# Attention inside a transformer block: two buffers for a key half, transposes behind the scores, query blocks last, exchange by DMA, and reciprocals spread through DRAM

## What was changed

Scores may now take the next group's first key half from its own buffer: kT has three blocks, two for the first half by the parity of the group and one for the second half, so the keys are split in mid-group and at tile 1 and 2 instead of at the boundary. Values are transposed half by half into a block of their own. TensorE issues the transposes of tile n-1 right behind the scores of n+1, the product with the values in three parts, and the query quarter last, except where the tile has a late output projection; early output projections use another block than PROJ. The rotary exchange is two DMAs on the one queue of SyncE instead of two ScalarE copies. Each unit's reciprocals, but the last's, are stored to DRAM and loaded back as a broadcast. Tiles with 640 keys compute 768 columns.

```diff
-            if width == 640:
-                return [(0, 320), (320, 640)], 320
-            return [(0, 512), (512, width)], 512
+            return [(0, QB), (QB, max(width, QB + NSMALL))]
...
+            def swap_halves(out, src, done):
+                sp.dma_start(out[0:64, :], src[64:128, :]).then_inc(done, 16)
+                sp.dma_start(out[64:128, :], src[0:64, :]).then_inc(done, 16)
...
+            for n in range(NT):
+                g, u, t, unit = place(n)
+                if t == 0 and u in (1, 2) and g + 1 < NKV:
+                    k_swap(g + 1, u - 1)
+                if t == 1 and unit:
+                    sp.wait_ge(recip_ready, unit)
+                    sp.dma_start(r_scratch[(unit - 1) % 2].rearrange("(t p) -> p t", p=P), row_recip[:, (unit - 1) % 2, :],
+                                 allow_slow_non_contiguous=True).then_inc(r_stored, 16)
+                if t == 1 and unit + 2 < NU:
+                    q_swap(unit + 2)
+                if t == 2 and unit:
+                    sp.wait_ge(r_stored, 16 * unit)
+                    if unit >= 3:
+                        sp.wait_ge(ctx_scaled, unit - 2)
+                    sp.dma_start(r_spread[:, (unit - 1) % 2, :], r_scratch[(unit - 1) % 2].partition_broadcast(P))\
+                        .then_inc(r_loaded, 16)
...
+                for number in LOAD_AT.get(n, ()):
+                    load_job(number)
...
+        def out_bank(n):
+            return KV_BANK[1] if n % TILES < TILES // 2 and n // TILES + 1 < NKV else PROJ
+
+        def pv_parts(n):
+            unit, t = n // TPB - 1, n % TPB
+            if unit < 0:
+                return []
+            half = TPB if unit % UNITS >= HPG else 2
+            first = 0 if unit % UNITS else 1
+            return {first: [(0, 0, 2 * half - 2)], 2: [(1, 0, half)], 3: [(1, half, 2 * half)]}.get(t, [])
...
             for n in range(NT):
                 g, u, t, unit = place(n)
-                boundary = n % TILES == TILES - 1
-                if not boundary:
+                if n + 1 < NT:
                     scores(n + 1)
+                if n:
+                    turn(n - 1)
                 w = unit + AHEAD_Q
-                if w < NU:
...
-                    quarter(PROJ, wq[w % HPG], w % UNITS // HPG, t, q_quarter)
...
-                if t in (1, 3) and unit:
-                    times_v(unit - 1, t // 2)
-                if (u, t) == (0, 3):
-                    turn_values(g)
-                if t == 1 and unit:
-                    turn_recips(unit - 1)
-                if t == 0 and n:
-                    turn(n - 1)
+                late_out = n in outs and out_bank(n) is PROJ
+                if w < NU and late_out:
+                    q_quarter_part(n)
+                for side, j0, j1 in pv_parts(n):
+                    times_v(unit - 1, side, j0, j1)
+                for q in kv_quarters(n):
+                    kv_quarter_part(g + 1, q)
+                if w < NU and not late_out:
+                    q_quarter_part(n)
+                if (u, t) in ((0, 3), (1, 1)):
+                    turn_values(g, u)
...
-                if t:
-                    turn(n - 1)
-                if boundary and g + 1 < NKV:
-                    scores(n + 1)
```

More of the change, by code:

```diff
@@ L71 @@
 AHEAD_Q = 3
-NQ, NO = HPG, HPG
+NO = HPG
 def first_tile(n):
@@ L148, in jobs_at, with job_at, load_tiles, kv_quarters @@
     return [(g + LATER[kind], kind, h) for kind, h in JOBS_AT.get(u, ()) if g + LATER[kind] < NKV]
+def job_at(n):
+    jobs, t = jobs_at(n // TILES, n // TPB % UNITS), n % TPB
+    return jobs[JOB_TILES.index(t)] if t in JOB_TILES and JOB_TILES.index(t) < len(jobs) else None
+JOB_TILE = {job_at(n): n for n in range(NT) if job_at(n)}
+MOD2_LOADS = {0: [(0, kt) for kt in range(KT)], 1: [(1, 0)], 2: [(1, 1)], 3: [(1, 2)], 4: [(1, 3)], 5: [(2, 0)],
+              6: [(2, 1)], 7: [(2, 2)], 8: [(2, 3)], 10: [(3, 0), (3, 1)], 11: [(3, 2)], 12: [(3, 3)]}
+def load_tiles():
+    at = {}
+    for number in range(10, len(JOBS_LIST)):
+        back = 1 if JOBS_LIST[number][1] == "O" and JOBS_LIST[number - 1][1] == "O" else 2
+        at.setdefault(JOB_TILE[JOBS_LIST[number - back]] + 1, []).append(number)
+    return at
+def kv_quarters(n):
+    g, at = n // TILES, n % TILES
+    if g + 1 == NKV or at >= NB * HPG * TPB // 2 - 1:
+        return []
+    return ([0] if at == 0 else []) + [at + 1]
 JOBS_LIST = all_jobs()
+LOAD_AT = load_tiles()
 CAST_RANK, FULL_RANK = {}, {}
@@ L391, in wait_used, with k_swap, q_swap @@
                     sp.wait_ge(w_cast, CAST_RANK[job] + 1)
+            def swap_halves(out, src, done):
+                sp.dma_start(out[0:64, :], src[64:128, :]).then_inc(done, 16)
+                sp.dma_start(out[64:128, :], src[0:64, :]).then_inc(done, 16)
+            def k_swap(g, half):
+                i = g * NB + half
+                sp.wait_ge(kv_sums, (g * 2 * NB + half + 1) * (KT - 1))
+                if i:
+                    sp.wait_ge(k_roped, i)
+                swap_halves(k_sined, k_raw[:, half, :], k_swapped)
+            def q_swap(w):
+                sp.wait_ge(q_sums, (w + 1) * (KT - 1))
+                if w:
+                    sp.wait_ge(q_roped, w)
+                swap_halves(sined, q_raw[:, w % 2, :], q_swapped)
             def load_x(b, loaded):
@@ L427, in _ @@
[L427 to L433, removed]
+            load_job(2)
+            load_job(3)
+            k_swap(0, 0)
+            load_job(4)
+            load_job(5)
+            q_swap(0)
@@ new lines, in _ @@
+            load_job(6)
+            k_swap(0, 1)
+            load_job(7)
+            q_swap(1)
+            load_job(8)
+            load_job(9)
+            for n in range(NT):
[14 more added lines that the diff above has]
+                        .then_inc(r_loaded, 16)
+                if g == NKV - 1:
+                    for j, kt in MOD2_LOADS.get(n % TILES, ()):
+                        if j:
+                            sp.wait_ge(mod2_sums, (j - 1) * KT + kt + 1)
+                        elif kt == 0:
+                            sp.wait_ge(scores_ready, TILES * (NKV - 1))
+                        load_mod2(j, kt)
+                for number in LOAD_AT.get(n, ()):
+                    load_job(number)
+                if n == NT - 2 * TPB:
+                    sp.wait_ge(mod2_steps, 13)
+                    sp.wait_ge(q_quarter, NU * KT)
+                    for i in range(TPB):
+                        sp.dma_start(x_first[i][:, :], x_dram[i * P:(i + 1) * P, :]).then_inc(x_first_loaded, 16)
@@ L540, in _ @@
                     q_lo_part(unit + 1)
[L541 to L544, removed]
+                if t == 2 and unit + 2 < NU:
+                    q_sin_part(unit + 2)
+                    q_add(unit + 2)
+                if t == 1 and u in (1, 2) and g + 1 < NKV:
+                    k_sin_part(g + 1, u - 1)
+                    k_add(g + 1, u - 1)
                 for w in split_slots(n):
                     ctx_lo_part(w)
[L547 to L557, removed]
+                job = job_at(n)
+                if job and job[1] == "O":
+                    wo_lo_part(job)
+                elif job:
+                    cast(job)
                 if g == NKV - 1:
@@ L625, in v_hi_part @@
                 act.copy(v_hi[:, half * TPB:(half + 1) * TPB, :].rearrange("p t d -> p (t d)"),
-                         turn_bank(("V", g, half))).then_inc(v_hi_done, 1)
+                         KV_BANK[1]).then_inc(v_hi_done, 1)
             def turn(n):
+                unit, t = n // TPB, n % TPB
+                if unit:
+                    act.wait_ge(side_done, 2 * unit - 1 + t // 2)
                 for c, (j0, nj) in enumerate(chunks_of(n)):
@@ L639, in r_copy @@
             def r_copy(unit):
-                act.wait_ge(r_turned, unit + 1)
-                if unit >= 2:
-                    act.wait_ge(ctx_scaled, unit - 1)
+                act.wait_ge(r_turned, 1)
+                act.wait_ge(ctx_scaled, unit - 1)
                 act.copy(r_spread[:, unit % 2, :], turn_bank(("R", unit, 0))).then_inc(r_copied, 1)
@@ L711, in _ @@
                     q_hi(unit + 1)
-                if t == 0:
-                    if unit + AHEAD_Q < NU:
-                        q_first_part(unit + AHEAD_Q, PROJ)
-                    if u < HPG and g + 1 < NKV:
-                        kv_first_part(g + 1, u, KV_BANK[0])
-                if t == 1 and unit:
-                    r_copy(unit - 1)
-                if t == 2 and unit + 2 < NU:
-                    k_before = (g + 1) * NB if u < 2 else (min(g + 1, NKV - 1) + 1) * NB - (1 if u == 2 and g + 1 < NKV else 0)
-                    q_swap(unit + 2, k_before)
-                if t == 3 and u in (1, 2) and g + 1 < NKV:
-                    k_swap(g + 1, u - 1, unit + 3)
+                if t == 1 and unit + AHEAD_Q < NU:
+                    q_first_part(unit + AHEAD_Q, PROJ)
+                for q in kv_quarters(n - 1) if n else []:
```

(126 more changed lines are left out.)

209 lines of the change are left out of this document (77 added, 132 removed).

## The computation

```python
h = layernorm(x) * (1 + ca) + sa
q, k, v = (dequant_matmul(h, w, s) for ...)            # w - 8, scaled in groups of 128 rows
q, k = apply_rope(q, cos, sin), apply_rope(k, cos, sin) # x * cos + rotate_half(x) * sin
k, v = repeat(k, 4), repeat(v, 4)
scores = where(causal, einsum('bhqd,bhkd->bhqk', q, k) / sqrt(128), min)
ctx = einsum('bhqk,bhkd->bhqd', softmax(scores), v)
x = x + ga * dequant_matmul(ctx, wo, so)
h = layernorm(x) * (1 + cb) + sb
x = x + gb * (silu(h @ Wg.T) * (h @ Wu.T)) @ Wd.T
```

## Where the time went without the edit

| What | Value |
|---|---|
| time, median of 3 | 1378.19 us (1376.61 to 1378.56) |
| the profiled execution, its own time | 1379.35 us |
| its span in the trace | 1377.6 us |
| TensorE busy (share of the span) | 1233.0 us (90%) |
| VectorE busy | 916.9 us (67%) |
| ScalarE busy | 703.9 us (51%) |
| GpSimd busy | 543.9 us (39%) |
| DMA, share of 16 engines | 12.8% |
| from 450 to 570 us: TensorE, VectorE busy | 109.88, 84.02 us of 120 |
| from 690 to 810 us: TensorE, VectorE busy | 110.93, 80.15 us of 120 |

### Its profile

The page is one execution under the profiler, slowest core; times in us unless marked ns, Lnnn a source line. Parts: engine busy times, 40 slices in busy tenths (PEclk is TensorE's granted clock), DMA queues, the critical chain, the costliest instruction groups (busy, mean ns, idle before and its releaser), DMA issues. The chain is left out here.

```text
span 1377.6 us, 19761 instructions
## 1 busy us (share of the span) xinstructions
PE 1233.0 (90%) x7100; PEld 1026.5 (75%) x7100; DVE 916.9 (67%) x1516; ACT 703.9 (51%) x1504; POOL 543.9 (39%) x411
## 2 busy tenths in 40 slices
PE   3699989998999899989998999899988789789998
PEld 2477877787778777877787778777876578668786
DVE  7788657865786577757775776577757685564444
ACT  2467545655565556545665556565654274324221
POOL 2756334533453255424543354335433142330200
PEclk9789999999999999999999999999999899999999
DMA  5012000100011001100210021001112110112222
GB/s 207 17 38 62 16 8 24 54 23 9 24 48 31 8 24 46 32 9 3 67 31 9 1 65 37 8 1 47 47 46 61 32 62 1 54 58 71 68 72 93
DMA packets 27743, 55.57 MB, mean 40 GB/s; under 512 B 2992, under 2 KB 3248, under 8 KB 27648
## 3 DMA queue, kind: packets, MB, share of 16 engines
q1 hardware_dynamic: 27648, 54.31, 12.8%
HBM read 52.20 MB, written 2.10 MB: 39 GB/s over the span
## 5 line engine op out<-in xcount | busy, mean ns | idle before, releaser
L631 ACT CAST pT_hi<-ps 128x512 fp32r<-128x512 f32 (+3 forms) x384 | 172.1, 485 | 293.9 <-PE ps L1113 293.1
L791 DVE TENSOR_TENSOR pT_lo<-ps,pT_hi 128x512 fp32r<-128x512 f32 (+3 forms) x384 | 200.8, 551 | 88.8 <-ACT pT_hi L631 88.0
L796 DVE TENSOR_REDUCE neg_max<-ps 128x1 f32<-128x256 f32 (+7 forms) x256 | 191.8, 749 | 50.1 <-PE ps L1104 48.7
L636 ACT ACTIVATE probs<-ps,neg_max 128x256 f32<-128x256 f32 (+7 forms) x256 | 194.2, 759 | 5.7 <-DVE neg_max L796 4.9
L1113 PE MATMUL ps<-ident,probs 128*128 128x128 f32 x1152 | 173.0, 275 | 21.9 <-DVE v_lo L783 8.9
L498 POOL TENSOR_TENSOR ctx_lo<-ctx_full,ctx_hi 128x512 fp32r<-128x512 f32 x63 | 85.6, 1363 | 260.4 <-ACT ctx_hi L650 260.4
L1149 PE MATMUL ps<-pT_hi,v_hi 128*128 128x256 f32 x640 | 186.5, 291 | 0.0
L1150 PE MATMUL ps<-pT_lo,v_hi 128*128 128x256 f32 x640 | 185.6, 290 | 0.0
L1151 PE MATMUL ps<-pT_hi,v_lo 128*128 128x256 f32 x640 | 185.5, 290 | 0.0
L1113 PEld LDWEIGHTS ps<-ident,probs 128*128 128x128 f32 x1152 | 136.6, 141 | 59.4 <-issue 28.6
L816 DVE TENSOR_TENSOR acc<-ps,acc 128x512 f32<-128x512 f32 x64 | 44.3, 692 | 190.3 <-PE ps L1161 190.3
(11 more groups left out here) (188 smaller groups left out, 2671.9 us busy)
## 6 DMA issues: line engine op xcount, KB each, us to landing
w_int<-in_wjobs SPq DMA_DIRECT2D x80, 256.0 KB, 2.6
raw<-in_ffn SPq DMA_DIRECT2D x28, 384.0 KB, 3.0
w_scale<-in_sjobs SPq DMA_DIRECT2D x32, 256.0 KB, 3.3
pT_hi_place<-in_x SPq DMA_DIRECT2D x3, 1024.0 KB, 9.7
w_full<-in_wmod SPq DMA_DIRECT2D x8, 256.0 KB, 2.7
out<-acc SPq DMA_DIRECT2D x8, 256.0 KB, 3.0
ctx_hi_place<-in_wmod SPq DMA_DIRECT2D x1, 1024.0 KB, 5.2
ctx_lo_place<-in_wmod SPq DMA_DIRECT2D x1, 1024.0 KB, 7.4
```

The source lines that it names most:

```text
L631: act.copy(turned_parts(n, j0, nj)[0], chunk_view(n, c, nj)).then_inc(turn_hi, 1)
L636: act.activation(probs_view(n), scores_view(n), ACT.Exp, bias=neg_max[:, n % 2:n % 2 + 1], scale=-1.0, accum_out=row_sum[:, unit % 2, t:t ...
L791: dve.tensor_tensor(lo, chunk_view(n, c, nj), f32(hi), ALU.subtract).then_inc(turn_lo, 1)
L796: dve.tensor_reduce(neg_max[:, n % 2:n % 2 + 1], view, AX.XY if len(view.shape) == 3 else AX.X, ALU.min).then_inc(min_ready, 1)
```

## Expected

Through attention TensorE was taken to set the time, busy about 110 us of every 120, losing mostly to VectorE. Terms -37 (waits) - 22 (reciprocals' transposes) + 6 (wider scores) = -53 us gave 1325 us, between 1292 and 1362 us.

## On the chip

New time over old: 1.038, so slower.

The changed kernel takes 1430.29 us (median of 4 runs, 1427.59 to 1432.48) against 1378.28 us before: 1.038 times as long (95% interval 1.036 to 1.040), 52 us slower. The profiled execution took 1429.41 us.

A forecast was written before the change was run, and what follows sets the result against it.

The forecast's parts named there:

- the round trip through DRAM: Reciprocals stored, then loaded as broadcast: wanted some 11 us later; load lands in 3.3 us, the store has the rest.
- The prediction's own way to a slower kernel: Slow store or blocked in-order queue: 3 us wait per unit, 63 units, 189 us lost, about 1514 us; chance of slower 0.14.
- The reciprocals' transposes: They leave TensorE: four hold the pipeline for 0.35 us, 63 times, 22 us won.
- The waits on the query quarter: TensorE's q_raw waits at block PROJ, counted with v_lo: two thirds of 56 us won, 37 us.
- The exchange on ScalarE: Swaps taken from ScalarE were said to lie off the path; no term in the sum.
- The wider scores: Tiles with 640 keys compute 768 columns: 0.95 us grows by a fifth, 0.19 us in 32 tiles, 6 us lost.

## Afterwards

### Why the prediction was wrong

The prediction was 1325 us, 53 us faster; the kernel took 1430 us, 52 us slower. **The main cause is the store of a unit's 512 reciprocals to DRAM in pieces of 4 bytes.** Without it the changed kernel took 1294 us, so it costs 136 us: TensorE is idle 97 us more, and the same matmuls take 41 us more, at a mean granted clock of 0.943 instead of 0.983. With the store in pieces of 16 bytes, put in order by ScalarE, it took 1297 us, faster than both kernels.

- **The step that failed: the round trip through DRAM fits into the rest of a unit.** The prediction allowed some 11 us for the trip. It costed the load by a broadcast of 256 KB that landed in 3.3 us, and gave the store the remaining 8 us without a row for a store of single numbers. In the trace after, a store issued at 559.80 us let the load behind it go at 567.80, and another, issued at 510.63, at 520.86: 8 to 10 us; the load takes a further 4.8 us. So the trip takes about 13 us: a store issued at 544.66 had its broadcast at 557.87, and VectorE had stood 2.10 us for it. The room was as predicted; the store's time was not.
- **The price was not only the wait at the end of that trip.** The prediction's own way to a slower kernel was each unit waiting for its scaled context, and it got a chance of 0.14. The trace shows that wait at 20.8 us. More, 45.7 us, went through weights of the output projection that stood behind the load in the same queue: VectorE stood 6.77 us for them in one place, and TensorE's transposes for VectorE. A long wait cost twice: behind that one the granted clock was 0.50 (1.2 GHz) until 582 us, and matmuls of 0.28 us took 0.41 us. The prediction had no term for that. With no wait for the store anywhere on that queue the kernel still took 1433 us, the broadcast landing 11.7 us after its issue instead of 3.7: the store delays the transfers behind it by itself. The prediction priced a DMA as its own latency, and not by what follows it.
- **Moving the store to another queue wins back a fifth.** With the store issued by ScalarE, and nothing waiting for it on SyncE's queue, the kernel took 1405 us. The Trainium skill, "DMA: Bandwidth & Descriptors", section "Queues, rings and completion order", says that a transfer's semaphore increment lands only after every earlier write of the same DMA engine, across its queues. The trace agrees with that: weights on SyncE's queue then still took 6.7 us to land, against 3.6 without the store. No run parts this rule from other things that the two queues may share.
- **The reciprocals' transposes: right in sign, mis-sized.** Predicted 22 us, from 0.35 us for four transposes of probabilities; left out of the kernel before, they gave 33 us, 0.52 us for each of 63 units.
- **The waits on the query quarter: this step failed too.** With the quarter last in a tile, two thirds of 56 us of waits (q_raw 48.6, v_lo 7.4) were to go. In the changed kernel without the store, waits on q_raw are still 44 us: those in front of the quarter fell from 37.1 to 2.2 us, those in front of the output projection rose from 11.5 to 41.9. They moved. The order gains in other ways: the quarter put back ahead cost 15 us; the transposes put back to the tile's end, on TensorE and VectorE both, cost 117 us, about half of it idle time of TensorE and 23 us matmuls of scores that start late behind transposes, the rest longer matmuls at a granted clock of 0.949 instead of 0.983.
- **The exchange on ScalarE was said to lie off the path; it does not in the new order.** Put back on ScalarE without the store it cost 31 us: VectorE then waits 57.3 us for ScalarE's high parts instead of 17.9, and TensorE's transposes for VectorE. With the store present, putting it back changed nothing (1432 us): the store hid the gain.
- **The wider scores** were to lose 6 us; the rows give 1.05 us instead of 0.95 in 32 tiles, 3 us.

The gain without the store was thus 85 us, not 53, and the store turned it into a loss. That 1294 us lies inside the predicted range is in part luck, since the terms of the sum were off in both directions. The parts don't add up to 85 us, since each was undone with the others in place.

### What to carry to other kernels

Before a small transfer goes into a queue that also feeds the critical path, find out the size of its pieces on the DRAM side: lay the data out so that a partition writes 16 bytes side by side, as here, and undo the order on an engine with idle time. Price a DMA by everything that is issued behind it, on every queue. Count a long wait of TensorE with the slower matmuls behind it. Take for off the path only what stays off it in the order after the change.

### What the hardware showed that was not expected

- The size of a piece, and not the number, made the store slow: 128 pieces of 4 bytes 1395 us, 512 pieces of 16 bytes 1296 us, no store 1294 us. The broadcast behind landed in 10.8, 4.0 and 3.7 us. The Trainium skill, "DMA: Bandwidth & Descriptors", section "Specifications", says that transfers under 512 bytes are done by read-modify-write; here 16-byte pieces cost almost nothing, so the step that hurts lies between 4 and 16 bytes, at least for pieces side by side in DRAM as here. What the DMA engine does with a 4-byte piece no run here shows.
- The same 4-byte store added to the kernel before, on ScalarE's queue, cost 2 us (1380.0 us, ratio 1.0017); little but weights is loaded beside it there.
- A read with a stride of 16 bytes in one operand took VectorE 1068 ns instead of 687 for 128x512 float32. Given to ScalarE as a strided copy, it cost 3 us over no store at all.
- The first of three 512-column matmuls takes 475 ns right behind transposes and 400 ns behind other matmuls; the second takes 401 and 395 ns.
- During a wait of TensorE of 6.76 us the granted clock fell from 1.00 to 0.50, and it was still 0.50 while TensorE worked from 577.5 to 582 us. Over the whole kernel the mean granted clock is 0.943 with the store and 0.983 without, and the same 6848 matmuls are busy 1206.1 and 1165.1 us.
